# At most four of GpSimd's gathers under way, and four PSUM banks for the sums of the relation stage

**Profiler page.** One profiled execution on the slowest core, in us unless ns is written; L12 is line 12 of the kernel. 1 busy time (PEld: TensorE's weight loads), 2 busy tenths in 40 slices (PEclk: granted clock), 3 DMA queues, 4 the chain that ended last, 5 costly groups with the idle time before them and its releaser, 6 DMA issues.

```text
span 1909.4 us, 23018 instructions
## 1 busy us (share of the span) xinstructions
PE 1443.4 (76%) x6382; PEld 955.9 (50%) x6382; DVE 1225.9 (64%) x2866; ACT 606.6 (32%) x1753; POOL 1332.2 (70%) x1335
## 2 busy tenths in 40 slices
PE   5566567788888887766999977677667777786993
PEld 3233245565665555545886434344333333365992
DVE  6999877788888887737334115444544444477655
ACT  0687411136666664132323320000000000015435
POOL 0688577777777777769886727777777777723666
PEclk8899678979999999888999988888986676666996
DMA  5011043445544444310201565333333333314556
GB/s 96 10 32 32 15 105 106 107 105 133 146 116 118 123 116 107 106 27 1 66 1 23 141 178 172 105 106 106 106 105 105 105 105 105 105 37 131 156 154 187
DMA packets 110952, 186.05 MB, mean 97 GB/s; under 512 B 31578, under 2 KB 78125, under 8 KB 110701
## 3 DMA queue, kind: packets, MB, share of 16 engines
q0 software_dynamic: 56480, 134.84, 27.3%
q1 hardware_dynamic: 54349, 49.75, 9.3%
HBM read 152.80 MB, written 31.43 MB: 96 GB/s over the span
## 4 chain that ended last, share of the span: by engine, by line
POOL 35%; PE 25%; DVE 19%; issue 14%; DMA 6%; DVEq 0%; ACT 0%; POOLq 0%; SPq 0%; ACTq 0%
POOL gath L934 31%; DVE hot_c L675 6%; PE ps L975 5%; PE ps L1450 5%; DMA gath<-y_tab,index_b 4%; PE ps L1414 4%; PE ps L1399 3%; DVE hot_r L666 2%; PE ps L1888 2%; PE ps L1899 2%; DMA gath<-h_tab,index_a 1%; DVE gath L1014 1%; POOL acc_all L1834 1%; DVE acc L966 1%; POOL wide L1834 1%
## 5 line engine op out<-in xcount | busy, mean ns | idle before, releaser
L975 PE MATMUL ps<-gath,hot 128*125 128x260 f32 (+1 forms) x1808 | 617.4, 477 | 280.7 <-DVE gath L1014 99.3
L975 PEld LDWEIGHTS ps<-gath,hot 128*125 128x125 f32 x1808 | 356.7, 223 | 501.1 <-DMA gath<-y_tab,index_b 180.7
L934 POOL DMA_INDIRECT gath<-h_tab,index_a x464 | 447.0, 963 | 151.8 <-issue 137.2
L934 POOL DMA_INDIRECT gath<-y_tab,index_b x440 | 417.4, 949 | 166.8 <-issue 122.6
L966 DVE TENSOR_TENSOR acc<-acc,ps 125x257 f32 (+1 forms) x672 | 284.1, 423 | 319.2 <-PE ps L975 289.6
L707 PE MATMUL ps<-hot_c,pay 125*128 125x440 f16 (+1 forms) x901 | 193.0, 366 | 66.2 <-ACT pay L696 63.6
L762 POOL DMA_INDIRECT slot_tab_b<-sent_word_b,sent_to_b x136 | 168.1, 1236 | 36.3 <-issue 36.3
L752 POOL DMA_INDIRECT slot_tab<-sent_word,sent_to x102 | 130.4, 1279 | 82.1 <-DVE sent_to L514 51.3
L696 ACT ACTIVATE pay<-hot_r,plan_b 125x128 f16<-125x128 f16 x578 | 172.0, 386 | 0.0
L707 PEld LDWEIGHTS ps<-hot_c,pay 125*128 125x128 f16 x901 | 87.0, 100 | 164.3 <-ACT pay L696 84.9
L1014 DVE TENSOR_TENSOR gath<-gath,ps 128x1024 f32<-128x1024 f32 x116 | 135.9, 1212 | 0.0
(11 more groups left out here) (360 smaller groups left out, 2033.2 us busy)
## 6 DMA issues: line engine op xcount, KB each, us to landing
y_tab<-ybuf SPq DMA_DIRECT2D x25, 448.0 KB
y_slots<-y_buf SPq DMA_DIRECT2D x64, 128.0 KB, 1.9
gath<-h_tab,index_a POOLq DMA_INDIRECT x464, 2.8
gath<-y_tab,index_b POOLq DMA_INDIRECT x440, 2.8
h_tab<-hbuf SPq DMA_DIRECT2D x25, 113.8 KB
xa<-in_x SPq DMA_DIRECT2D x1, 2800.0 KB
xa<-in_x SPq DMA_DIRECT2D x5, 560.0 KB
xn_tab<-acc SPq DMA_DIRECT2D x5, 560.0 KB
```

What stands on the lines that cost most here:

```text
L934: p.indirect_dma_start(gath[:, ring(k) + s, 0:width], None, table, bass.IndirectOffsetOnAxis(ap=index[g][:, col:col + 1], axis=0)).then_in ...
L975: ins = t.matmul(ps[0:NP, 4 + q % 2, 0:width], hot[:, s, :], gath[:, s, 0:width], start=(e == 0), stop=(e == n - 1))
```

**Old kernel.**

- median of three runs: 1909.69 us
- the profiled execution's own time: 1911.35 us
- its span in the trace: 1909.4 us
- mean granted clock of TensorE: 0.867
- busy: TensorE matmul / weight load: 1443.4 / 955.9 us
- busy: VectorE: 1225.9 us
- busy: ScalarE: 606.6 us
- busy: GpSimd: 1332.2 us
- attention gathers (464), first and last start: 233.6 to 820.8 us
- relation gathers (440), first and last start: 1133.9 to 1684.2 us

**Task.**

```python
x = x + _L0_gnn_ref(_layernorm(x, axis=-1), edge_index, L0_gnn_W, L0_gnn_a_l, L0_gnn_a_r)
x = x + _L0_ffn_ref(_layernorm(x, axis=-1)[None], ...)[0]
x = x + _L1_gnn_ref(_layernorm(x, axis=-1), src, dst, edge_type_4, L1_gnn_self_W, L1_gnn_self_b, L1_gnn_rel_W)
x = x + _L1_ffn_ref(_layernorm(x, axis=-1)[None], ...)[0]
...
# attention (first block)
msg = att[:, :, None] * h[col]
out_h = jax.ops.segment_sum(msg, row, num_segments=n)
...
# relation (third block)
for r in range(N_REL):
    mask = (edge_type == r)[:, None]
    msgs = jnp.where(mask, x_src @ rel_W[r], msgs)
agg = jax.ops.segment_sum(msgs, dst, num_segments=num_nodes)
...
# experts (fourth block)
for e in range(E):
    h = jax.nn.gelu(tokens @ w1[e] + b1[e], approximate=False)
    y = h @ w2[e] + b2[e]
    out = out + combine[:, e:e + 1] * y
```

**Change tried.** Before every second gather, GpSimd waits until the gather three before it has landed, so that with the pair that it then issues at most four are under way. In the last stage, where gathers of tokens and of results alternate, each gather of tokens waits for the one two before it. In the relation stage the sums go round four PSUM banks (4 to 7) in place of two; the attention stage keeps its two.

```diff
@@ -61,6 +61,8 @@
 
 TAIL = E // 128 // GRP
 AWAY = 23
+
+UNDER_WAY = 4
 LOAD = 4
 AW = 260
 U5 = 5
@@ -922,6 +924,7 @@
...
     def gather_group(p, k, table, width, g):
         per = GRP * 128 // unit[g]
         if k == TAIL:
@@ -931,6 +934,9 @@
                 p.wait_ge(summed[g], per * (k - DEEP) + per // 2 * (half + 1))
             for s in range(half * 4, half * 4 + 4):
                 col = k * GRP + s
+                if s % 2 == 0 and col >= UNDER_WAY:
+                    landed, slot = divmod(col - UNDER_WAY + 1, GRP)
+                    p.wait_ge(s_gath[ring(landed) + slot], 16 * filled[g](landed, ring(landed) + slot))
                 p.indirect_dma_start(gath[:, ring(k) + s, 0:width], None, table,
                                      bass.IndirectOffsetOnAxis(ap=index[g][:, col:col + 1], axis=0)
                                      ).then_inc(s_gath[ring(k) + s], 16)
@@ -958,21 +964,26 @@
         v.tensor_tensor(hot[:, ring(k):ring(k) + GRP, :], iota_p[:, 0:NP].unsqueeze(1).to_broadcast([128, GRP, NP]),
                         at.unsqueeze(2).to_broadcast([128, GRP, NP]), ALU.is_equal).then_inc(ready, 1)
 
+
+    sum_banks = {"a": (4, 5), "b": (4, 5, 6, 7)}
+    sum_p = lambda g, q, width: ps[0:NP, sum_banks[g][q % len(sum_banks[g])], 0:width]
+
     def add_unit(v, g, q, offset, width):
         v.wait_ge(summed[g], q + 1)
         if q:
             v.wait_ge(added[g], q)
         at = acc[:, bass.ds(offset, width)]
-        v.tensor_tensor(at, at, ps[0:NP, 4 + q % 2, 0:width], ALU.add).then_inc(added[g], 1)
+        v.tensor_tensor(at, at, sum_p(g, q, width), ALU.add).then_inc(added[g], 1)
 
     def sum_unit(t, g, k, j, width):
         n = unit[g] // 128
         q = GRP // n * k + j
-        if q >= 2:
-            t.wait_ge(added[g], q - 1)
+        ahead = len(sum_banks[g])
+        if q >= ahead:
+            t.wait_ge(added[g], q - ahead + 1)
         for e in range(n):
             s = ring(k) + n * j + e
-            ins = t.matmul(ps[0:NP, 4 + q % 2, 0:width], hot[:, s, :], gath[:, s, 0:width], start=(e == 0), stop=(e == n - 1))
+            ins = t.matmul(sum_p(g, q, width), hot[:, s, :], gath[:, s, 0:width], start=(e == 0), stop=(e == n - 1))
         ins.then_inc(summed[g], 1)
 
     def attention_vector(v):
@@ -1818,6 +1829,9 @@
         def gather_x(u):
             if u >= MOE_BODY:
                 p.wait_ge(turned, u - MOE_BODY + 1)
+            landed = u - (2 if u > BACK_FROM else UNDER_WAY - 1)
+            if landed >= 0 and (u % 2 == 0 or u > BACK_FROM):
+                p.wait_ge(s_gath[landed % MOE_BODY], moe_gathered(landed))
             p.indirect_dma_start(gath[:, u % MOE_BODY, 0:D], None, xn_tab,
                                  bass.IndirectOffsetOnAxis(ap=node_i[:, u:u + 1], axis=0)).then_inc(s_gath[u % MOE_BODY], 16)
 
@@ -1829,6 +1843,9 @@
             if n in (0, BACK_FIRST):
                 for j in range(Y_BODY):
                     p.wait_ge(y_put[j], 16 * ((MOE_TILES if n else LISTS[0]) // Y_BODY))
+            landed = n - UNDER_WAY + 1
+            if BACK_FROM + n >= MOE_TILES and n % 2 == 0 and landed >= 0:
+                p.wait_ge(s_gath[back_slot(landed)], slot_filled(back_slot(landed), landed // GRP))
             if n >= GRP:
                 p.wait_ge(s_gath[back_slot(n)], slot_filled(back_slot(n), n // GRP - 1))
             p.indirect_dma_start(back_rows(n, 128), None, y_slots[0 if n < BACK_FIRST else 1],
```

**After the run.** New time over old: 1.0255, so slower.

The kernel became slower: 1957.92 us (median of 8 runs, 1955.05 to 1965.12) against 1909.78 us before, a ratio of 1.0255 (95% interval 1.024 to 1.0269). The prediction was 1919 us, with a range that ended at 1928 us.

A forecast was written before the change was run, and what follows sets the result against it. GpSimd's gathers, 1.25 us apart, were taken to set the pace; stalls of 7 us at the relation stage's start, 2 us in the attention stage and 1 us in the last add 10 us to 1909.7: 1919 us, range 1911 to 1928.

The forecast's parts named there:

- GpSimd sets the pace: Both gather stages: GpSimd issues a gather every 1.25 us (949 ns of issue plus the gap), never held up by the ring.
- what delays it delays the end: End of the kernel: the chain of waits ends in the last gather of results and its 3.02 us landing.
- a satisfied wait is free: GpSimd's gathers: 50 that waited for a ring slot also show a gap of at most 0.3 us.
- the four banks are worth zero: Relation stage: banks let TensorE run ahead of VectorE's adds, but the last unit waits for the last landing; counted zero.
- a smaller queue doesn't shorten the landings: Start of the relation stage: even the quickest first landing takes 5.5 us, so the delay is put down to other traffic.
- The start of the relation stage: Relation stage's slow first landings: pairs take 3.7 us in place of 2.5, 7 times 1.2 us, less a little: 7 us.
- the 1 us: End of the last stage: one stall from the new wait, put at 1 us.
- the term for the attention stage: Attention stage: single landings reach 6.9 us, so a few stalls of 1 us each make 2 us.
- The rest of the relation stage: Relation stage behind its slow start: no stall term given, as nearly all waits were taken to be satisfied.
- The step before it: Every even gather: the one three back is 3.75 us old, the median landing 2.8 us, so nearly all waits are satisfied.

**Why the prediction missed by 39 us.**

The forecast was 1919 us, 10 us over the kernel before, with a range that ended at 1928 us; measured were 1957.92 us. The main cause of the outcome: with at most four gathers under way GpSimd, which sets the pace, can't issue on while a gather lands late, and each such wait moves everything behind it. With the limit alone, and two banks, the kernel took 1956.28 us (ratio 1.0256); with four banks alone 1907.45 us (1.0001). With the same waits asking for the gather fifteen before, so that they were always satisfied, it took 1907.96 us (1.0001), and with at most six under way 1910.12 us (1.001). Point by point:

- That GpSimd sets the pace, and that what delays it delays the end, held. The gaps ahead of gathers grew by 31 us in the attention stage and 17 us in the relation stage, the two stages by 28.9 and 15.8 us, and the span by 44.2 us.
- That a satisfied wait is free and the four banks are worth zero held, as the runs with four banks alone and with satisfied waits show. In the two stages GpSimd never waited for TensorE: each ring slot had been free for at least 4.7 us.
- That a smaller queue doesn't shorten the landings held. In the attention stage 85 of 464 gathers landed over 3.3 us after their start before, and 83 after. At the start of the relation stage, where weights are loaded beside the gathers (5.26 MB on the hardware queue in 1160 to 1187 us after the change), the first 21 gathers landed that late before and the first 12 after. Fewer gathers started in that stretch, but their landings took 6.2 us in the mean against 6.1 us.
- The start of the relation stage was put at 7 us. Its five waits are 8.6 us. The mechanism was right; that the sum came so near is partly luck, as it was put together from seven waits of 1.2 us and the trace has five of 1.7 us in the mean. At the end of the last stage the 1 us has 1.7 us against it.
- The step that failed is the term for the attention stage, "a few stalls of 1 us each make 2 us", a size off by a factor of fourteen. The stage lost 28.9 us: it has 42 gaps, which over the usual 0.30 us hold 0.75 us each in the mean. I had read the median (2.8 us) and the longest (6.9 us) of the landings and taken the second for rare. The rest of the relation stage, behind its start, was counted as zero and lost 8.8 us in 12 gaps.
- The step before it was off as well: the gather three back is 3.75 us old when its landing is asked for, so a landing up to 3.75 us costs nothing. A gather that has to wait begins 0.26 us after the landing, so 3.5 us is the bound, and 0.74 us after it where the wait for a free ring slot stands there too, so that it is 3.0 us at every fourth gather. Moving the wait to the odd gathers, where it stands alone, gave 1943.3 us in place of 1957.92 us (1956.28 us with two banks).

The trace of before held the answer. In its attention stage 76 landings take over 3.5 us and 112 over 3.0 us. A replay of the stage with those landings (gathers 1.252 us apart, each even one not before the third one before it has landed, plus 0.25 us, or 0.74 us at every fourth) gives stalls of 33.0 us, and 21.0 us in the relation stage. Measured were 31.5 and 17.4 us, of which 29.4 and 11.5 us stand behind a late landing. With 0.25 us everywhere the replay gives 22.3 and 16.4 us, and with no lag at all 16.1 and 14.0 us. With the 1 us for the last stage the forecast would have been some 1965 us with both lags, 1949 us with the short one and 1941 us with none, all above the range. The replay is too high for the relation stage, as it lets 21 gathers land late at the start where 12 did. Both lags stand in the trace of before, in its last stage: 18 gathers of tokens that waited for TensorE, with no second wait ahead of them, began 0.26 us after its signal, and the one at 1795.94 us, with a wait in an instruction of its own ahead of it, began 0.74 us after.

What stays open: 9 gaps with 8.0 us in all are not explained by a landing. Eight stand before gathers 137, 227 and 317 of the attention stage and 24, 114, 204, 294 and 384 of the relation stage, 90 apart. With the wait moved to the odd gathers, four gaps before gathers 137, 227, 317 and 407 ended 1.55 us after the landing waited for, in place of 0.26 us. With two banks and the limit, gaps of this kind stand before the same nine gathers and one more. With the waits always satisfied, in a program as long, there are none. What they are wasn't tried.

**What to carry to other kernels.**

Where one engine issues transfers at a steady pace and that pace bounds the stage, a limit on how many are under way costs the excess of every landing over the limit's time: sum the tail of the landing times, not their median or their longest. A limit costs next to nothing when it is longer than nearly all landings: six under way, 6.25 us, cost 0.1%, which is hardly more than the noise, and four, 3.75 us, 2.6%. If an engine must wait for a transfer, put that wait where no other wait stands; here that gave back 0.7%. Add the engine's lag behind a wait to each landing, and read it where the kernel as it is already waits for something.

**What the runs showed of the hardware.**

- Gathers beside a packet of program code land late more often. Before the change, of those with at most 100 packets of loads beside them, 50 of the 303 gathers with such a packet (from 3 us before their start to their landing) landed after over 3.3 us, and 13 of the 493 without one; the medians are 2.8 us in both. In 395.5 to 400 us after the change no load runs, and yet the gather of 395.35 landed after 4.0 us, and the one of 399.57, which waited for it, began after 0.79 us of idle time in place of 0.30 us. The DMA queues in that stretch:

```profile
q0 software_dynamic: 175, 0.51, 42.2%
q8 instruction: 1, 0.02, 1.8%
```

One packet of 16 KB of instructions took 1.31 us on its DMA engine. Landings with such a packet and no load beside them account for 8.1 us of the gaps in the attention stage; that the packet is the cause is argued from the trace, no run varied it. The Trainium skill, in "Runtime: NRT & Kernel Launch", section "Instruction fetch mechanics", puts code in blocks of 16 KB and calls the cost of passing to the next one "mostly hidden". The trace shows packets of that size (55 before the change, and 81 smaller ones), and the cost hidden as long as GpSimd doesn't wait for a landing: before the change, landings of up to 5.0 us beside them held it up by nothing.

- A gather whose wait isn't satisfied when GpSimd comes to it begins 0.26 us after the landing, or 0.74 us after it where a second wait stands there and the landing's wait is an instruction of its own; satisfied, the wait adds nothing to the 0.30 us between two gathers. The same two lags, 0.26 us and 0.74 us, stand behind signals of TensorE in the last stage before the change.
- The same wait in front of odd gathers and of even ones differed by 0.7% of the whole kernel, 1943.3 us against 1956.28 us with two banks and 1957.92 us with four.
